# The causal mask of a second attention pass: 128 selects on GpSimd, or a mask product accumulated in PSUM

**Profile.** The page is one execution under the profiler, slowest core; times in us unless marked ns, Lnnn a source line. Parts: engine busy times, 40 slices in busy tenths (PEclk is TensorE's granted clock), DMA queues, the critical chain, the costliest instruction groups (busy, mean ns, idle before and its releaser), DMA issues. The chain is left out here.

```text
span 583.3 us, 9675 instructions
## 1 busy us (share of the span) xinstructions
PE 457.9 (79%) x3318; PEld 261.9 (45%) x3318; DVE 383.6 (66%) x984; ACT 279.0 (48%) x518; POOL 293.6 (50%) x451
## 2 busy tenths in 40 slices
PE   1646556889888889888987979797979889999734
PEld 1323233455444544554554545453545455555322
DVE  6134128787678776977597759866887679878211
ACT  3112110556555555465645654465556556656611
POOL 4152534463648355745675375836592536326331
PEclk9998567999999999999999999999999989999985
DMA  8910033122102111211121111211120212110000
GB/s 172 149 34 0 11 92 65 42 57 74 38 19 57 46 49 53 56 47 47 38 73 47 47 38 47 56 31 55 33 66 13 65 46 65 47 30 2 20 0 18
DMA packets 25207, 28.34 MB, mean 49 GB/s; under 512 B 6788, under 2 KB 21508, under 8 KB 24964
## 3 DMA queue, kind: packets, MB, share of 16 engines
q1 hardware_dynamic: 24440, 27.22, 19.6%
q10 hardware_dynamic: 720, 0.53, 0.4%
HBM read 19.07 MB, written 8.39 MB: 47 GB/s over the span
## 5 line engine op out<-in xcount | busy, mean ns | idle before, releaser
L694 ACT ACTIVATE pt<-s_bank 128x512 f32<-128x512 f32 (+1 forms) x352 | 187.7, 557 | 99.8 <-PE s_bank L1161 98.7
L575 POOL TENSOR_SCALAR_AFFINE_SELECT pt<-pt 128x512 f32<-128x512 f32 x128 | 89.1, 704 | 152.1 <-ACT pt L694 151.9
L1133 PE MATMUL s_bank<-k_aug,q_aug 96*128 96x128 bf16 (+3 forms) x512 | 125.1, 307 | 12.3 <-DVE bmax L910 7.5
L1161 PE MATMUL s_bank<-q_aug,k_aug 98*128 98x256 bf16 (+3 forms) x512 | 127.6, 301 | 7.4 <-ACT pt L694 5.0
L910 DVE TENSOR_REDUCE bmax<-s_bank 128x4 f32<-128x512 f32 x128 | 83.4, 684 | 37.8 <-PE s_bank L1143 37.7
L904 DVE TENSOR_REDUCE negm<-s_bank 128x1 f32<-128x512 f32 x128 | 85.7, 681 | 21.4 <-PE s_bank L1143 20.8
L1177 PE MATMUL o_bank<-pt,v_aug 128*32 128x512 f32 (+3 forms) x1024 | 89.0, 441 | 6.8 <-DVE o_tm L949 6.2
L1133 PEld LDWEIGHTS s_bank<-k_aug,q_aug 96*128 96x128 bf16 x512 | 46.8, 100 | 82.9 <-issue 38.2
L1143 PE MATMUL s_bank<-mask_b,id_b 128*128 128x256 bf16 (+1 forms) x320 | 81.9, 256 | 0.0
L1161 PEld LDWEIGHTS s_bank<-q_aug,k_aug 98*128 98x128 bf16 x512 | 45.3, 98 | 33.2 <-ACT pt L694 10.7
L906 DVE TENSOR_REDUCE negm<-s_bank 128x2 f32<-128x512 f32 x64 | 42.7, 681 | 10.2 <-PE s_bank L1143 10.2
(11 more groups left out here) (145 smaller groups left out, 698.8 us busy)
## 6 DMA issues: line engine op xcount, KB each, us to landing
k_aug<-k_dram SPq DMA_DIRECT2D x192, 32.0 KB
q_dram<-qparts SPq DMA_DIRECT2D x24, 128.0 KB, 2.3
k_dram<-kparts SPq DMA_DIRECT2D x24, 128.0 KB, 2.3
q_aug<-q_dram SPq DMA_DIRECT2D x32, 96.0 KB
x_in<-x SPq DMA_DIRECT2D x8, 256.0 KB, 3.5
q_aug<-q_dram SPq DMA_DIRECT2D x32, 64.0 KB
out<-dx_ffn SPq DMA_DIRECT2D x8, 256.0 KB, 2.5
q_aug<-aug_q SPq DMA_DIRECT2D x2, 768.0 KB
```

What stands on the lines that cost most here:

```text
L575: pool.affine_select(out=blk, in_=blk, compare_op=ALU.is_ge, fill=0.0, base=0, pattern=[[0, G], [1, P]], channel_multiplier=-1).then_inc(m ...
L694: act.activation(pt[s % 2][:, a:a + n], s2_bank[(g + i) % 2][:, 0:n], ACT.Exp).then_inc(exp_done, 1)
L1133: pe.matmul(bank[:, col:col + n], q_aug[p][0:MROW, head, q * P:(q + 1) * P], k_aug[p][0:MROW, head, 0:n], start=(col == 0), stop=False)
L1161: last = pe.matmul(s2_bank[(g + i) % 2][:, c * w:(c + 1) * w], k_aug[p][0:KROWS, G * g + h, j * P:(j + 1) * P], q_aug[p][0:KROWS, G * g + ...
```

**Starting point.**

- median of 3 runs: 586.73 us
- the profiled execution: 585.18 us, span 583.3 us
- TensorE matmul / weight load: 457.9 us (79%) / 261.9 us (45%)
- VectorE: 383.6 us (66%)
- ScalarE: 279.0 us (48%)
- GpSimd: 293.6 us (50%)
- granted TensorE clock, mean: 0.946
- DMA: 28.34 MB, 49 GB/s over the span

**Reference program.**

```python
def attention(x):                                     # after a layernorm
    q, k, v = heads(x @ Wq.T + bq), heads(x @ Wk.T + bk), heads(x @ Wv.T + bv)
    scores = q @ k.T / sqrt(8) + where(pos_q >= pos_k, -slope[h] * abs(pos_q - pos_k), -inf)
    return unheads(softmax(scores) @ v) @ Wo.T + bo

x = x + retention(layernorm(x))
x = x + ffn(layernorm(x))
x = x + attention(layernorm(x))
x = x + ffn(layernorm(x))
```

**Patch.** The second pass opens its PSUM bank with the first score product, and ends with one more product: the mask matrix `mask_b` (stationary) times the identity, repeated over the heads of the unit, is added onto the diagonal blocks. The 128 selects on GpSimd are dropped, and the value product waits for the exponentials instead of the selects. The operands stay at 96 and 98 rows. VectorE's attention residual gets a wait for the previous sequence's ffn2 sum, which the order of GpSimd's queue had implied.

```diff
 SLOT_STEP = {
     "second pass": 7,
-    "mask 0": 10,
-    "mask 1": 13,
-    "mask 2": 14,
-    "mask 3": 16,
...
-            def mask_diagonal(s, b, g, j):
-
-                reach(pool, exp_done, b, N2 * g + EXPS_OF[j], NG * N2)
-                blk = pt[s % 2][:, PT_AT[j]:PT_AT[j] + G * WIDTH[j]].rearrange("p (h q) -> p h q", h=G)[:, :, 0:P]
-                pool.affine_select(out=blk, in_=blk, compare_op=ALU.is_ge, fill=0.0, base=0,
-                                   pattern=[[0, G], [1, P]], channel_multiplier=-1).then_inc(masked, 1)
...
                 reach(dve, x2b_ready, b)
+                reach(dve, ffn_out["ffn2"], b - 1)
                 dve.tensor_tensor(x_3[p][:].rearrange("p t d -> p (t d)"), c_bank[:],
...
                 w = WIDTH[j]
+                bank = s2_bank[(g + i) % 2]
                 for c, h in enumerate(heads):
-                    last = pe.matmul(s2_bank[(g + i) % 2][:, c * w:(c + 1) * w],
-                                     k_aug[p][0:KROWS, G * g + h, j * P:(j + 1) * P],
-                                     q_aug[p][0:KROWS, G * g + h, j * P:T], start=True, stop=True)
-                last.then_inc(s2_full, 1)
+                    pe.matmul(bank[:, c * w:(c + 1) * w], k_aug[p][0:KROWS, G * g + h, j * P:(j + 1) * P],
+                              q_aug[p][0:KROWS, G * g + h, j * P:T], start=(c == 0), stop=False)
+                n = len(heads)
+                pe.matmul(bank[:, 0:n * w].rearrange("p (c q) -> p c q", c=n)[:, :, 0:P], mask_b[:],
+                          id_b[:].rearrange("p (o q) -> p o q", o=1).to_broadcast([P, n, P]),
+                          start=False, stop=True).then_inc(s2_full, 1)
...
             def weigh_values(s, b, g, j):
...
-                reach(pe, masked, b, NT * g + j + 1, NG * NT)
+                reach(pe, exp_done, b, N2 * g + EXPS_OF[j], NG * N2)
```

More of the change, by code:

```diff
@@ L337, in build @@
         s2_full, exp_done = sem("s2_full"), sem("exp_done")
-        masked, pv_done = sem("masked"), sem("pv_done")
+        pv_done = sem("pv_done")
         o_copied, o_turned = sem("o_copied"), sem("o_turned")
@@ L569, in split_rest @@
                         .then_inc(rest[n], 1)
-            def mask_diagonal(s, b, g, j):
-                reach(pool, exp_done, b, N2 * g + EXPS_OF[j], NG * N2)
-                blk = pt[s % 2][:, PT_AT[j]:PT_AT[j] + G * WIDTH[j]].rearrange("p (h q) -> p h q", h=G)[:, :, 0:P]
-                pool.affine_select(out=blk, in_=blk, compare_op=ALU.is_ge, fill=0.0, base=0,
-                                   pattern=[[0, G], [1, P]], channel_multiplier=-1).then_inc(masked, 1)
             def iteration(b):
                 for at, s, g, k in slots(b):
-                    for j in range(NT):
-                        for slot in due(SLOT_STEP[f"mask {j}"], b, g, k):
-                            mask_diagonal(*slot, j)
                     for n in sequence_at("residual bias", POOL_STEP["residual bias"], b, at):
```

**After the run.** The edit cost 1.8% of the run time.

The kernel with the change took 596.48 us (median of 4 runs, 595.75 to 598.07), the kernel before 586.32 us in the runs beside it. The ratio is 1.018, with a 95% interval of 1.014 to 1.023: slower by about 10 us.

The account below looks back on a forecast made before the run. The prediction took TensorE, with its fixed queue, to bound the steady part, though not tightly. It summed 29 - 12 - 10 = +7 us on 586.7, so 594 us, with a range of 582 to 604 us.

Parts of the forecast that it names:

- The price of the products: TensorE, second pass: 352 mask products add 0.92 us per group of four heads, 29 us over 32 groups.
- the weight loads are hidden: TensorE, second pass: the mask products' weight load seems hidden, as in the first pass; no time counted for it.
- The return from the dropped selects: GpSimd queue: dropping selects brings work behind them sooner and shortens the path to the value product; about 12 us returned.
- the shorter path from exponential to value product: Attention: without selects between them, value products follow exponentials sooner; part of the 12 us return, not sized alone.
- the work queued behind the selects: GpSimd: work behind selects comes late; TensorE waits 7.4 us for normalised ffn rows, 6.8 us for mixed ones.
- What the waits take in: TensorE: about 10 us of the added work fills waits it now spends on VectorE and the rows of maxima.
- The way to the other side: GpSimd's blocked queue causes most TensorE idling; halving it saves some 35 us, about 580 us; faster by over 0.5%: chance 0.24.

**Why the prediction was right in sign and size, and which steps of it were wrong.**

The forecast was 594 us as the sum 29 - 12 - 10: 29 us of added array time, 12 us given back by the dropped selects, 10 us taken in by waits that TensorE has anyway. The change measured 596.48 us against 586.32 us, +1.8%. The main cause is the added columns on TensorE: with the products alone added, and the selects kept, the kernel took 595.8 us (ratio 1.019), and with products of the same number that move 16 columns per head instead of 128 it took 587.86 us (ratio 1.002). Two terms of the sum were wrong, by 12 and 9 us in opposite directions, and their errors nearly cancelled: the sign rests on the products' price, which was right, but that the sum came within 3 us was luck.

**The price of the products, 29 us of array time: right.** From the start of a 128-column product to the next matmul 0.06 us pass in the changed kernel, as forecast; 256 columns took 0.12 us where 0.11 was estimated. That the weight loads are hidden was right too: with narrow products the same 352 loads of 98 ns are issued, the next matmul starts 0.02 us after a narrow product, and about 2 us of cost remain (587.86 against 585.57 us with no product at all).

**The return from the dropped selects, 12 us: this step failed.** With the selects dropped and nothing added the kernel took 585.57 us, ratio 1.001 (0.998 to 1.004). With the products in place, keeping or dropping them made no difference either (595.8 against 596.48 us). The 12 us had two sources. One was the shorter path from exponential to value product, but in the kernel before the weight loads of the value product waited only 1.1 us for the selects. The other was the work queued behind the selects: the prediction had taken GpSimd's wait for the exponentials, 139 us before the selects, as a sign that work behind it comes late. But TensorE's wait for the normalised rows of the feed-forward was 7.4 us before, 7.4 us with the selects dropped and 7.0 us in the changed kernel: those rows hang on their own chain, statistics on VectorE and then a power and four scalings on GpSimd, which the selects did not hold up. Where the selects did delay something, the mixed rows of the feed-forward (wait 6.8 us before, 3.4 us with the selects dropped) and the normalised rows of the retention layer (2.5 us, then none), the time was waited off again, most of it for VectorE's split maxima (5.7 to 8.7 us): all of TensorE's listed waits between 110 and 540 us came to 52.3 us before and 52.5 us with the selects dropped.

**What the waits take in, 10 us: mis-sized; the term came out at 19 us.** 29 us of columns, by the distances between starts, cost 10 us, so about 19 us went into time that TensorE would have stood. 14 us of them show in its listed waits between 110 and 540 us: 52.3 us before, 38.0 us with the products added and the selects kept. Where the other 5 us went is open; a part may lie in the clock, whose mean was 0.938 to 0.950 in the four executions with products and selects and 0.927 to 0.944 in the 13 of the kernel before beside them. The same product set a second time cost 15 us more (611.14 us), as there was less waiting left: 37.9 us of listed waits in the changed kernel and 27.5 us with the products doubled. VectorE holds a part of these waits: its share of the listed ones fell from 31.8 to 23.9 us in the changed kernel. With its row maxima halved in width and no selects, the products raised the ratio from 0.970 to 1.000, about 18 us, where they cost 10 us with full maxima; so, with the selects gone, I estimate that about 8 us of what was taken in stood against VectorE's maxima, give or take 5 us by the intervals. With the selects kept it does not come out so: there the products cost about 6 us with halved maxima (ratios 1.002 and 1.012), less than with full ones.

**The way to the other side, that GpSimd's blocked queue is behind most of TensorE's idle time: ruled out for this kernel, and in part true of a neighbour.** The selects returned nothing here, because VectorE's full maxima hold the same pace. With maxima over every second column alone the kernel took 586.39 us (ratio 1.002), with the selects dropped alone 585.57 us (1.001), and with both 568.88 us (0.970). Each of the two limits hid behind the other, and only easing both gained 3%. The change as made could not gain: what it frees is on GpSimd, which was not the only limit, and what it costs is on TensorE, whose waits could take in only a part of the new columns.

**What to carry to other kernels.**

Taking work off an engine is worth what the next limit leaves: when it gives nothing, ease the suspected second limit too and look at the pair, since here two reductions that changed nothing one by one (ratios 1.001 and 1.002) made the kernel 3% faster together. When a change moves work from one engine to another, run the two halves alone, as a small net result can be a right sum of two wrong terms. Price short products by the distance between starts, not by their busy time, and expect a second set of products to cost more than the first, since waits fill up.

**What the runs showed of the hardware.**

- The cost of these bf16 products on TensorE went with their columns: 352 products with 2,048 columns a group cost 10 us, 352 with 256 columns a group about 2 us, though their busy time in the profile fell only from 85.8 to 62 us. The next matmul started 0.06 us after one of 128 columns and 0.02 us after one of 16.
- A row maximum on VectorE over 256 columns with a step of two took 0.42 us, over 512 columns 0.68 us.
- A VectorE instruction with two inputs in SBUF and GpSimd instructions on SBUF held each other up. The mix of two SBUF tensors (`xr_ffn`, 128x512) took 0.74 us in the changed kernel and 2.65 us beside a difference and two selects on GpSimd, ending 0.5 us after the second select; two selects took 1.23 us there and 2.12 us beside two mixes in the kernel before. By shape, over a whole kernel whose row maxima read every second column, first with, then without selects:

```profile
L863 DVE SCALAR_TENSOR_TENSOR xr_ffn<-dx_ffn,mu_sb,xnt_ffn 128x512 f32<-128x512 f32 x16 | 20.6, 1285 | 13.5 <-POOL dx_ffn L544 13.4
```

```profile
L849 DVE SCALAR_TENSOR_TENSOR xr_ffn<-dx_ffn,mu_sb,xnt_ffn 128x512 f32<-128x512 f32 x16 | 12.6, 785 | 13.3 <-POOL dx_ffn L540 13.3
```

The Trainium skill, "SBUF — State Buffer", section "Who interferes with whom", says that a VectorE instruction with two SBUF inputs contends with a GpSimd instruction that reads SBUF, and that the one that comes later is blocked and not slowed. The trace agrees that such pairs wait for each other (1285 against 785 ns). That the earlier one goes first it does not bear out in the order of recorded starts: the mix is recorded from 246.80 us, behind the difference at 246.70 us but ahead of the selects at 247.69 us, and it still ended after both selects.
